# Gating in two banks inside the drain, block compares for places, and a second scatter for doubled tokens

## The edit

- Tiles 0 to 5 (`EARLY` = 6) are normed in the last steps of the pipeline: ScalarE makes `normed_rows`, GpSimd multiplies by gamma and adds beta (`expert_rows`). TensorE transposes and multiplies tiles 0 to 3 by the gate in step `LAST`, ahead of the output projection of own-attention tile 7; transposes alternate between `bank_k` and `bank_tr`, and the logits go to two banks.
- The residuals and norms of tiles 6 and 7 are made together by VectorE after the last integers of the drain.
- Choices are made on the logits, without softmax, first for 6 tiles and then for 2. The shares (one exponential of a difference, and a reciprocal) go to ScalarE and GpSimd. Rounding by a large constant replaces integer shifts, and the two choices' slots come from one product and one reduction.
- The one-hot places come from 4 comparisons of 128x512 where there were 16 of 128x128.
- `rows` is stored in two parts and the residual base in three.
- Each expert tile has two scatters: the second takes rows whose token has both its choices in that tile; all other rows are out of bounds there. It waits until the first has landed. The rows of `b2` are no longer gathered by GpSimd's indirect DMA but spread by two plain DMAs of SyncE.

```diff
+EARLY = 6
...
-            sp.wait_ge(row_copied, T)
-            sp.wait_ge(cw_ready, 1)
...
+            def store_base(lo, hi):
+                sp.wait_ge(base_ready, hi)
+                sp.dma_start(out_rows[lo * P:hi * P].rearrange("(t p) d -> p t d", p=P), x_sb[:, lo:hi]).then_inc(base_stored, 16)
+            def store_rows(lo, hi, part):
+                sp.wait_ge(row_ready, min(hi, EARLY))
+                sp.wait_ge(cw_ready, part)
+                sp.dma_start(rows[lo * P:hi * P].rearrange("(t p) r -> p t r", p=P), xr[:, lo:hi]).then_inc(rows_stored, 16)
+            store_base(0, 3)
+            store_base(3, 5)
+            store_rows(0, EARLY, 1)
+            sp.wait_ge(xr_ready, T - EARLY)
+            store_rows(EARLY, T, 2)
+            store_base(5, T)
+            def out_bias(j, par):
+                experts = [sp.value_load(tile_e[0:1, b, at(j, 1)], min_val=0, max_val=E - 1) for b in range(LANES)]
+                after(sp, y_sum, j - 1)
+                for b, e in enumerate(experts):
+                    sp.dma_start(b2_rows[BLOCK * b:BLOCK * b + BLOCK, par, :],
+                                 b2[at(e, 1), :].rearrange("e d -> (e d)").partition_broadcast(BLOCK)).then_inc(b2_ready[par], 16)
+            sp.wait_ge(tile_ready, 1)
+            out_bias(0, 0)
+            out_bias(1, 1)
+            with sp.Fori(1, TILES // 2) as r:
+                out_bias(2 * r, 0)
+                out_bias(2 * r + 1, 1)
+            sp.wait_ge(base_stored, 16 * 3)
+            sp.wait_ge(y_added[0], 32 * (TILES // 2))
+            sp.wait_ge(y_added[1], 32 * (TILES // 2))
...
+            def factors(lo, hi):
+                s = slice(lo, hi)
+                pool.wait_ge(ln2_r, hi)
+                pool.tensor_scalar(third_bias[:, :, s], r2[:, :, s], -1.0, None, ALU.mult).then_inc(third_scaled, 1)
+                pool.tensor_scalar(base_f[:, s], r2[:, 0, s], 1.0, None, ALU.add)
+                third_parts[0] += 1
+                pool.wait_ge(third_scaled, third_parts[0])
+                pool.tensor_tensor(third_bias[:, :, s], third_bias[:, :, s],
+                                   mv[:, 2, s, 0].unsqueeze(1).to_broadcast([P, 2, hi - lo]), ALU.mult).then_inc(factors_ready, 1)
+            def late_root(u):
+                inverse_root(r2[:, :, u:u + 1], ve[:, 2:4, u:u + 1], ((third_ve, 2 * (u - EARLY) + 2),), ln2_r)
+            def expert_rows(u):
+                pool.wait_ge(normed, u + 1)
+                pool.wait_ge(rows_ready, 16 * 8)
+                pool.tensor_tensor(xr[:, u, 0:D], xr[:, u, 0:D], gamma_row[:], ALU.mult).then_inc(row_scaled, 1)
+                pool.wait_ge(row_scaled, u + 1)
+                pool.tensor_tensor(xr[:, u, 0:D], xr[:, u, 0:D], beta_row[:], ALU.add).then_inc(row_ready, 1)
...
+                if i == LAST - 1:
+                    expert_rows(2)
+                    expert_rows(3)
...
-                if i in ADDED_LATE_AT:
-                    third_root(4 + ADDED_LATE_AT.index(i))
+                if i == LAST - 3:
+                    factors(0, 3)
+                    expert_rows(0)
+                    expert_rows(1)
+                if i == LAST - 2:
+                    third_root(4)
+                    factors(3, 5)
+                if i == LAST - 1:
+                    expert_rows(4)
+                    third_root(5)
+                if i == LAST:
+                    factors(5, 6)
+                    expert_rows(5)
...
-            def out_bias(j):
-                after(pool, y_sum, j - 1)
...
+            weighed = [0]
+            def weigh(ins):
+                weighed[0] += 1
+                ins.then_inc(p_chain, 1)
+                pool.wait_ge(p_chain, weighed[0])
+            def shares(lo, hi, part):
+                s, n = slice(lo, hi), hi - lo
+                pool.wait_ge(exp_ready, part)
+                weigh(pool.tensor_scalar(share[:, 1, s], share[:, 0, s], 1.0, None, ALU.add))
+                weigh(pool.tensor_tensor(share[:, 1, s], share[:, 1, s], neg_one[:, s], ALU.pow))
+                weigh(pool.tensor_tensor(share[:, 2, s], share[:, 0, s], share[:, 1, s], ALU.mult))
+                for k in range(TOPK):
+                    last = pool.tensor_tensor(cw[:, k, s], oh[:, k, s], share[:, 1 + k, s].unsqueeze(2).to_broadcast([P, n, E]),
+                                              ALU.mult)
+                weigh(last)
+                pool.tensor_tensor(xr[:, s, D:ROW], cw[:, 0, s], cw[:, 1, s], ALU.add).then_inc(cw_ready, 1)
+            for u in range(EARLY, T):
+                late_root(u)
+            factors(EARLY, T)
+            shares(0, EARLY, 1)
+            shares(EARLY, T, 2)
+            pool.wait_ge(place_ready, 1)
+            weigh(pool.tensor_tensor(choice_1[:, 1], slot_tile[:, 0], slot_tile[:, 1], ALU.subtract))
+            weigh(pool.tensor_scalar(choice_1[:, 1], choice_1[:, 1], 0.0, float(TOK), ALU.is_equal, ALU.mult))
+            weigh(pool.tensor_tensor(choice_1[:, 1], choice_1[:, 1], choice_1[:, 0], ALU.add))
             pool.wait_ge(tile_eq_ready, 1)
-            for k in range(TOPK):
-                last = pool.tensor_tensor(tile_oh[:, k * T:(k + 1) * T, :], tile_eq[:, k * T:(k + 1) * T, :],
-                                          token_1[:].unsqueeze(2).to_broadcast([P, T, TILES]), ALU.mult)
-                last.then_inc(tile_tokens_ready, 1)
+            pool.tensor_tensor(tile_oh[:].rearrange("p (k t) j -> p k t j", t=T), tile_eq[:].rearrange("p (k t) j -> p k t j", t=T),
+                               choice_1[:].unsqueeze(3).to_broadcast([P, TOPK, T, TILES]),
+                               ALU.mult).then_inc(tile_tokens_ready, 1)
...
-            for j in range(TILES):
+            def scatter(j, k):
                 par = j % 2
-                pool.wait_ge(y_ready, j + 1)
-                if j >= 1:
-
-                    pool.wait_ge(y_added[1 - par], 16 * ((j + 1) // 2))
-                pool.indirect_dma_start(out_rows, bass.IndirectOffsetOnAxis(ap=target_i[:, j:j + 1], axis=0),
+                if k == 1:
+                    pool.wait_ge(y_added[par], 32 * (j // 2) + 16)
+                elif j >= 1:
+                    pool.wait_ge(y_added[1 - par], 32 * ((j - 1) // 2) + 16)
+                pool.indirect_dma_start(out_rows, bass.IndirectOffsetOnAxis(ap=target_i[:, k, j:j + 1], axis=0),
                                         y_sb[:, par, :], None, bounds_check=TOK - 1, oob_is_err=False,
                                         compute_op=ALU.add).then_inc(y_added[par], 16)
+            pool.wait_ge(base_stored, 16 * 3)
+            for j in range(TILES):
+                pool.wait_ge(y_ready, j + 1)
+                scatter(j, 0)
                 if j + 4 < TILES:
                     gather(j + 4)
                 if j + 3 < TILES:
                     hidden_bias(j + 3)
-                if j + 2 < TILES:
-                    out_bias(j + 2)
+                scatter(j, 1)
...
+            def gate_transposes(u):
+                if u < EARLY:
+                    pe.wait_ge(row_ready, u + 1)
+                else:
+                    pe.wait_ge(xr_ready, u + 1 - EARLY)
+                after(pe, gtr_copied, u - 1)
+                for k in range(KC):
+                    last = transpose((bank_k, bank_tr)[u % 2][:, k * P:(k + 1) * P], xr[:, u, k * P:(k + 1) * P], ident[:])
+                last.then_inc(gtr_done, 1)
+            def gate_products(u):
+                pe.wait_ge(gtr_copied, u + 1)
+                dst = early_logits[:, u, :] if u < EARLY else late_logits[:, u - EARLY, :]
+                for k in range(KC):
+                    last = pe.matmul(dst, gate_cols[u % 2][:, k * P:(k + 1) * P], gate_sb[:, k, :], start=(k == 0), stop=(k == KC - 1))
+                last.then_inc(logit_done, 1)
...
-                if adds is not None:
+                if adds is not None and i < LAST:
                     own_out_transposes(adds)
...
                     cross_out(t)
+                if i == LAST:
+                    pe.wait_ge(st.vbd_ready, LAST)
+                    own_out_transposes(adds)
+                    gate_transposes(0)
+                    gate_transposes(1)
+                if i == LAST + 1:
+                    own_out_transposes(adds)
                 if adds is not None:
                     own_out(adds)
+                if i == LAST:
+                    for u in range(2):
+                        gate_products(u)
+                        gate_transposes(u + 2)
+                    for u in range(2, 4):
+                        gate_products(u)
...
+            for u in range(4, T, 2):
+                gate_transposes(u)
+                gate_transposes(u + 1)
+                gate_products(u)
+                gate_products(u + 1)
+            flat = oh_bf[:, :, :].rearrange("p t e -> p (t e)")
+            m, n = EARLY * E, T * E
+            ranks = bank_p[0]
             pe.wait_ge(oh_ready, 1)
             pe.wait_ge(tables_ready, TABLES)
```

(195 more changed lines are left out.)

134 lines of the change are left out of this document (26 added, 108 removed).

## The computation

```python
mu = jnp.mean(x, axis=-1, keepdims=True)
var = jnp.mean(jnp.square(x - mu), axis=-1, keepdims=True)
xn = (x - mu) * jax.lax.rsqrt(var + LN_EPS) * gamma + beta
probs = jax.nn.softmax(jnp.einsum('bld,de->ble', xn, gate_w), axis=-1)
w, idx = jax.lax.top_k(probs, TOP_K)                 # TOP_K = 2 of E = 8
w = w / jnp.sum(w, axis=-1, keepdims=True)
cw = jnp.sum(w[..., None] * jax.nn.one_hot(idx, E, dtype=x.dtype), axis=2)
h = jax.nn.gelu(jnp.einsum('bld,edh->eblh', xn, w1) + b1[:, None, None, :], approximate=False)
out_e = jnp.einsum('eblh,ehd->ebld', h, w2) + b2[:, None, None, :]
output = jnp.einsum('ble,ebld->bld', cw, out_e)
return output + residual
```

## Where the time went without the edit

| stretch of the span, us | PE busy | DVE busy | ACT busy | POOL busy | granted PE clock |
|---|---|---|---|---|---|
| 100 to 120, both attentions | 16.31 | 15.86 | 13.66 | 11.08 | 1.00 |
| 140 to 150 | 8.10 | 7.39 | 7.08 | 2.90 | 0.83 |
| 150 to 160, drain | 6.02 | 6.74 | 3.18 | 1.91 | 0.68 |
| 160 to 170, end of drain | 1.25 | 6.46 | 0.38 | 3.04 | 0.50 |
| 170 to 180, gate | 9.39 | 5.78 | 4.23 | 0.00 | 0.50 |
| 180 to 190, choices, places | 2.52 | 6.36 | 5.13 | 0.00 | 0.50 |
| 190 to 200, places, first gather | 5.24 | 7.96 | 2.26 | 3.39 | 0.60 |
| 280 to 320, expert tiles | 40.00 | 20.80 | 15.46 | 22.72 | 1.00 |

### One profiled run, no edit

One profiled execution on the slowest core, in us unless ns is written; L12 is line 12 of the kernel. 1 busy time (PEld: TensorE's weight loads), 2 busy tenths in 40 slices (PEclk: granted clock), 3 DMA queues, 4 the chain that ended last, 5 costly groups with the idle time before them and its releaser, 6 DMA issues.

```text
span 381.9 us, 8720 instructions
## 1 busy us (share of the span) xinstructions
PE 311.5 (82%) x2859; PEld 196.5 (51%) x2860; DVE 226.9 (59%) x548; ACT 167.4 (44%) x322; POOL 173.6 (45%) x225
## 2 busy tenths in 40 slices
PE   2888879989787876539157999999999999999980
PEld 2766557757575544318122555555555555555550
DVE  2478937787698987654774444555545555544410
ACT  2345775866757765213421333333433334443330
POOL 4026436282748633220044266665565655456411
PEclk9999999999999989555568999999999999999996
DMA  8917057195390300000164235444434445444310
GB/s 246 206 46 232 6 202 253 42 312 215 95 344 6 112 3 1 2 0 0 47 198 161 71 97 109 110 119 123 104 98 98 108 108 135 120 100 97 85 23 0
DMA packets 26104, 42.32 MB, mean 111 GB/s; under 512 B 2902, under 2 KB 20188, under 8 KB 26076
## 3 DMA queue, kind: packets, MB, share of 16 engines
q0 software_dynamic: 7680, 17.92, 19.4%
q10 hardware_dynamic: 10544, 16.78, 13.0%
q1 hardware_dynamic: 7852, 7.26, 7.0%
HBM read 37.71 MB, written 4.75 MB: 111 GB/s over the span
## 4 chain that ended last, share of the span: by engine, by line
PE 62%; DVE 21%; issue 5%; ACT 5%; DMA 2%; POOL 2%; POOLq 0%; ACTq 0%; DVEq 0%; SPq 0%
PE score_banks L936 19%; PE bank_o L959 18%; PE bank_p L599 7%; PE bank_tr L599 4%; PE bank_o L733 3%; PE score_banks L691 2%; PE bank_k L880 2%; DVE rmax L1018 2%; DVE probs L1025 2%; ACT ziT L1436 2%; DMA ctx_sb<-in_ctx 1%; DVE kb L1011 1%; PE bank_v L641 1%; DVE amax L1123 1%; DVE zi L1137 1%
## 5 line engine op out<-in xcount | busy, mean ns | idle before, releaser
L1436 ACT ACTIVATE x_sb<-w_sb 128x1024 f32 x40 | 42.3, 1059 | 111.8 <-PE bank_o L962 100.9
L936 PE MATMUL score_banks<-w_sb,wproj 128*64 x160 | 74.6, 610 | 1.3 <-DVE wproj L1379 0.8
L939 PE MATMUL score_banks<-xr,wproj 128*64 128x512 f32 x160 | 74.6, 610 | 0.0
L959 PE MATMUL bank_o<-w_sb,pT 128*64 x320 | 72.4, 379 | 0.9 <-issue 0.9
L962 PE MATMUL bank_o<-x_sb,pT 128*64 128x256 f32 x320 | 72.4, 379 | 0.0
L1365 DVE TENSOR_TENSOR probs<-score_banks,b_rows 128x512 f32<-128x512 f32 x40 | 27.7, 692 | 55.7 <-PE score_banks L939 55.7
L584 POOL DMA_INDIRECT out<-wproj,target_i x20 | 32.2, 1609 | 61.8 <-DVE wproj L1389 45.9
L959 PEld LDWEIGHTS bank_o<-w_sb,pT 128*64 128x64 f32 x320 | 43.8, 137 | 32.0 <-issue 11.9
L962 PEld LDWEIGHTS bank_o<-x_sb,pT 128*64 128x64 f32 x320 | 43.8, 137 | 0.0
L599 PE MATMUL bank_p<-ident,probs 128*128 128x128 f32 x288 | 43.7, 287 | 0.0
L936 PEld LDWEIGHTS score_banks<-w_sb,wproj 128*64 128x64 f32 x160 | 20.6, 139 | 40.2 <-issue 40.2
(11 more groups left out here) (226 smaller groups left out, 559.6 us busy)
## 6 DMA issues: line engine op xcount, KB each, us to landing
w_sb<-in_L_ffn_w ACTq DMA_DIRECT2D x15, 1024.0 KB, 7.5
rows<-xr SPq DMA_DIRECT2D x1, 1056.0 KB, 5.5
ctx_sb<-in_ctx SPq DMA_DIRECT2D x16, 64.0 KB, 3.5
w_sb<-in_L_ffn_w SPq DMA_DIRECT2D x1, 1024.0 KB, 7.5
out<-x_sb SPq DMA_DIRECT2D x1, 1024.0 KB, 7.7
x_sb<-in_x SPq DMA_DIRECT2D x1, 640.0 KB, 6.4
wproj<-rows,source_i POOLq DMA_INDIRECT x20, 2.9
b_rows<-in_L_ffn_b,slot_e_i POOLq DMA_INDIRECT x20, 4.4
```

The source lines that it names most:

```text
L936: pe.matmul(bank_s[half][0:BLOCK, :], xgT[:, k, 0:BLOCK], w1_sb[:, at(e, 1), k, cols].rearrange("p e f -> p (e f)"), start=(k == 0), stop= ...
L939: last = pe.matmul(bank_s[half][BLOCK:P, :], xgT[:, k, BLOCK:P], w1_lane[:, k, cols], start=(k == 0), stop=(k == KC - 1))
L959: pe.matmul(bank_o[0:BLOCK, 0:D], gT[:, c, 0:BLOCK], w2_sb[:, at(e, 1), c, :].rearrange("p e d -> p (e d)"), start=(c == 0), stop=(c == FC ...
L1436: return act.activation(dst, src, ACT.Copy)
```

## Forecast, written ahead of the run

One chain between drain and expert tiles, covered by no other work, was taken as the bound, with TensorE busy within the tiles. About 12 us gained against some 3.5 for the tail, net about 9: 378.0 us, range 373.0 to 383.5.

## Measured

Change in run time: -3.7%.

The changed kernel took 371.71 us (median of 4 runs, 370.23 to 372.05), the kernel before 386.02 us (median of 4, 382.68 to 387.65). The ratio is 0.9633, with a 95% interval of 0.9559 to 0.9706. The profiled execution took 370.23 us, with a span of 368.4 us against 381.9.

A forecast was written before the change was run, and what follows sets the result against it.

The forecast's parts named there:

- The step that failed: Last statistics to first logit reduction: 15.2 us falls to about 5; then the choices, 4.6 us before, take about 5.3.
- The drain: Its end moves later by about 1.5 us, as TensorE gates four tiles at half clock ahead of the last output projection.
- Places: Ranks and places after the choices, 4.4 us from 186.38 to 190.78, lose about 1.7 us.
- The comparisons: The comparisons for the places, 3.19 us before, lose about 0.8 us.
- The tail: Behind the last tile a second scatter waits for the first's landing: some 3.5 us more, 1.6 of it the issue.
- the second scatter costs nothing in the tiles: Inside the expert tiles GpSimd has 2.65 us free ahead of each scatter, so TensorE should stay full.
- the two tiles' norm and gate: After the last statistics, norm, transposes, copy and product of only two tiles take about 5 us instead of 15.2.
- The strongest way to slower: GpSimd's steps (6 us), ScalarE's norms and four gated tiles (5 us) delay the drain: 390 us; slower by over 1%: 0.05.

## Afterwards

### Why the prediction was wrong: the late tiles' gates were added to the chain, and they ran under the choices

The forecast was 378.0 us, with 373.0 to 383.5 as its range; measured were 371.71. The direction and the seat of the gain were right. The sum was short, and it was taken off a high starting time.

**The main cause of the measured gain.** From the last statistics of the drain to the last choices 7.15 us pass instead of 19.58, which is 12.4 us less; the two profiled spans differ by 13.5. Two overlaps make most of it, each shown by taking it away alone. With the choices of the first six tiles held until all logits were there, that stretch grew by 2.86 us, and the way to the experts' first matmul by 3.4. With tiles 0 to 3 gated after the last output projection instead of ahead of it, the stretch grew by 5.53 us while the statistics came 1.97 sooner, net 3.9 us to the first matmul. With both edits together the stretch grew by 8.40, the plain sum. Up to the first matmul of the experts, counted from the last reduction of scores, the kernel before took 51.6 us, the changed one 40.3, and the one without the two overlaps 47.2.

**The step that failed.** The prediction took about 5 us from the last statistics to the first reduction of logits, for the norm, transposes, copy and product of two tiles, and then added the choices as 5.3 us. Both sizes were right: with the choices held for all logits the first took 4.88 us, and the choices took 5.3 (169.51 to 174.81). But they were added, and the change lets them run side by side: the first bank's choices need nothing of tiles 6 and 7. The first reduction came 2.02 us after the statistics. That is 2.9 us of the miss, the largest term in it, and it can be read off the diff: the wait is for `hi` logits, 6 in the first round.

**The drain.** The prediction had it end 1.5 us later, by TensorE's gates of four tiles at half clock. From the last score reduction to the last statistics it took 3.4 us longer (20.49 for 17.12), less 0.7 us by which the step ahead had become shorter, the residual being out of VectorE's way there (8.18 us between the last two score reductions, for 8.84 in a trace of the kernel before in which the clock did not fall either). The part that was named came out at 1.97 us: by so much was it shorter with the gates behind it. The rest was not seen, and it comes earlier: the last reciprocal of the drain starts 12.3 us after the last score reduction, for 9.9 before. The projected residual of tile 5 is now behind the integers of tile 6 (the rounded output of its attention) on VectorE, and TensorE, which must have that bank free, stood still for 3.81 us. In the kernel before it makes the same 8 transposes in one row, from 153.47 to 155.39. Moreover VectorE's steps were slower where GpSimd makes its tile-wide products of the early norms. Timeline of the changed kernel, the same two VectorE steps twice:

```profile
150.50 0.91 POOL L533 TENSOR_TENSOR xr<-xr,gamma_row 128x256 f32<-128x256 f32 x1
...
150.86 0.83 DVE L1269 TENSOR_TENSOR own_o<-own_o,g_row 128x256 f32<-128x256 f32 x1
...
153.53 0.91 DVE L1284 TENSOR_SCALAR osq<-own_o,small 128x256 f32<-128x256 f32 x1
153.57 0.72 POOL L535 TENSOR_TENSOR xr<-xr,beta_row 128x256 f32<-128x256 f32 x1
...
155.31 1.09 PE L700 MATMUL bank_p<-ident,probs 128*128 128x128 f32 x4 [3.81 <-DVE x_sb L1291]
...
160.54 0.42 DVE L1269 TENSOR_TENSOR own_o<-own_o,g_row 128x256 f32<-128x256 f32 x1
...
162.22 0.35 DVE L1284 TENSOR_SCALAR osq<-own_o,small 128x256 f32<-128x256 f32 x1
```

Beside GpSimd's products the two steps took 0.83 and 0.91 us, alone 0.42 and 0.35. The Trainium skill, page "SBUF — State Buffer", section "SBUF: two separate sides", has VectorE and GpSimd share one pair of ports, which one instruction holds exclusively to its end, where the VectorE instruction reads two inputs in SBUF or runs in a 2-port mode. The first pair of rows fits that, as the step reads two inputs in SBUF. The second step reads one, and no row shows its mode. GpSimd's products took 0.72 to 0.91 us each there, where the prediction had 0.51. No run took GpSimd's products away, so this part is read from the traces and not isolated.

**Places.** Ranks and places were to lose 1.7 us and lost 1.9 (4.40 to 2.46 from the last choices to the places). The comparisons were to give 0.8 us. They became 0.66 shorter, and only 0.3 of that arrived at the gather's sources. VectorE's steps behind them set these, and one took 0.92 us for 0.45 beside a product of GpSimd, while the sources got a second step of 0.2. TensorE waited for GpSimd's marks of doubled tokens as well, 0.85 us behind the comparisons, but was done before VectorE. From the choices to the sources of the gather the two together gave 2.2 us.

**The tail.** For the second scatter the prediction had 3.5 us, and without it the end came 3.7 us sooner. The sum behind the 3.5 was not the one in the trace: the two scatters start 4.3 us apart, 2.7 until the first has landed and 1.6 until the next is issued, and the stretch from the last one to the end is 0.6 us shorter than with one scatter. Against the kernel before the end grew by only 2.1 us, because another 1.6 us went from it for a reason that the runs did not find. That the second scatter costs nothing in the tiles was right too: from the first tile's result to the last 154.41 us passed before and after, and 154.40 with one scatter.

**The clock.** Its falls and rises stood in no term of the sum. In the first expert tile of the kernel before TensorE's granted clock fell from full speed to half from 201.3 to 204.7 us, which costs 1.7 us of the stage (16.2 us with a fall, 14.5 to 14.9 without), and in the profiled execution of the changed kernel it did not. This is not a firm gain of the change. It stayed up in the changed kernel, in the one with held choices and in the one with one scatter. It fell with the gates moved behind the last output projection, alone and together with held choices. It fell as well with 8 instead of 12 filling matmuls, whose results nobody reads and which run between the places and the first expert tile. In the kernel before, 16 filling matmuls instead of 12 only moved the fall, to 206.9 us, and the time did not come down (ratio 1.0038, 1.0006 to 1.007). What decides it stays open. The timed executions of the changed kernel other than the profiled one took 371.69 to 372.05 us at a mean clock of 0.942 against 370.23 us at 0.946, which fits one fall more in each.

**The sum.** The terms as the prediction named them (10.2 for the two tiles' norm and gate, less 0.7 for the choices and 1.5 for the drain, 1.7 and 0.8 for the places, less 3.5 for the tail) give 7.0 us. The text rounded them up on its way to 9: the first three give 8.0 where it has 8.5 to 10, and with the places 10.5 where it has 12. To get from these 7.0 to the 13.5 between the two spans, add 2.9 for the overlap, 1.7 for the clock in the first tile and 1.4 at the end (3.5 expected, 2.1 seen), take away 1.2 in the drain (2.7 net for 1.5) and 0.3 in the places, and add 2.0 from ahead of the last score reduction. Of these 2.0 about 1.0 is a fall of the clock in attention that this execution of the changed kernel did not have. The other 1.0 stands already at the third last score reduction (131.17 for 130.12 us) and lies within the spread of the traces there (130.12 to 131.36). So without the clock and the spread the change is worth about 9.8 us. That this is near the 9 of the forecast is luck: the overlap and the tail (2.9 and 1.4) were missed one way, the drain and the places (1.2 and 0.3) the other, and 2.0 came from rounding.

**The start.** The 9 us were taken off 387.07 us, the median of three executions. A fourth took 382.68, and the medians of the same kernel beside the later runs were 382.37 and 381.96; the profiled execution, from which all terms were read, took 383.67. The miss of 6.3 us in time is these 3.4 us of the start and the 4.5 by which 13.5 exceeds 9, less 1.5 by which the changed kernel's median lies above its profiled execution.

The strongest way to slower, that GpSimd's and ScalarE's norms and TensorE's gates would hold up the drain, did happen, at 3.4 us instead of the 11 it allowed for.

### What to carry to other kernels

When a chain is split into an early and a late part, don't add the parts: go through the waits of the new order and ask what the early part can do while the late one is still in work. Add the terms up again before rounding, and take the gain off the execution in which its terms were read. Put work of an idle engine ahead of the last link of a drain if its price there is below its price behind it; here four tiles cost 2.0 us ahead and 5.5 behind. Compare stages between marks in the traces, since most repeat to hundredths of a microsecond where whole executions differ by microseconds, and count clock falls before putting a difference down to a change.

### What the hardware showed unexpectedly

After the same wait of TensorE the granted clock was down in one trace and not in another. Ahead of the transposes of `zi` it waited 1.72 us in both kernels. Before, the clock was at half from 139.9 to 143.3 us and the six transposes took 0.82 us:

```profile
140.00 0.82 PE L599 MATMUL bank_tr<-ident_bf,zi 128*128 128x128 bf16 x6 [1.72 <-DVE zi L1137]
```

In the changed kernel it stayed up, and they took 0.51:

```profile
138.96 0.51 PE L700 MATMUL bank_tr<-ident_bf,zi 128*128 128x128 bf16 x6 [1.72 <-DVE zi L1257]
```

The wait was 1.71 to 1.73 us in all eight traces. The fall was there in five of the six traces of edited kernels too, and not in that of the kernel before with 16 filling matmuls, which is the same kernel up to that point. It put the last score reduction about 1 us later. The Trainium skill, page "TensorE: Matmul & The Clock Gate", section "What's actually happening", says that the monitor's window runs freely, so that the same kernel meets a change of clock at different points from run to run. The executions here agree: executions of the kernel before have mean clocks from 0.916 to 0.934, and the lower ones are mostly the longer ones.

VectorE steps of 128x256 went from 0.42 to 0.83 us and from 0.35 to 0.91 us beside GpSimd steps that ran at the same time. And from the last scatter's end on GpSimd to the end of the program 6.8 us passed in the kernel before, 5.25 in the changed one with one scatter and 4.7 with two, which no run here explains.
